# Batch 0's scores taken straight from its fp32 projections, its head sums on TensorE, and a written-out order for the first six periods

**Profile.** The page is one execution under the profiler, slowest core; times in us unless marked ns, Lnnn a source line. Parts: engine busy times, 40 slices in busy tenths (PEclk is TensorE's granted clock), DMA queues, the critical chain, the costliest instruction groups (busy, mean ns, idle before and its releaser), DMA issues.

```text
span 220.3 us, 4773 instructions
## 1 busy us (share of the span) xinstructions
PE 192.9 (88%) x1648; PEld 168.3 (76%) x1648; DVE 168.0 (76%) x445; ACT 133.0 (60%) x317; POOL 123.6 (56%) x143
## 2 busy tenths in 40 slices
PE   0545746859989999999999999999999999999994
PEld 0224524429968997999799979997999799789993
DVE  4377488878987888888888888889899988546532
ACT  2112566665867686669666976677566676544541
POOL 4435599999689538652966296629663874010000
PEclk9999998875999999999999999999999999999999
DMA  6777997563402323332323232323000000000000
GB/s 178 212 190 213 229 341 217 147 191 97 142 4 95 98 71 95 100 98 74 95 95 98 71 98 88 104 76 95 3 0 27 0 3 1 24 3 1 24 3 24
DMA packets 22055, 20.52 MB, mean 93 GB/s; under 512 B 1904, under 2 KB 20368, under 8 KB 22032
## 3 DMA queue, kind: packets, MB, share of 16 engines
q1 hardware_dynamic: 19280, 18.75, 29.7%
q10 hardware_dynamic: 2752, 1.48, 2.7%
HBM read 12.88 MB, written 7.34 MB: 92 GB/s over the span
## 4 chain that ended last, share of the span: by engine, by line
PE 79%; POOL 10%; DMA 4%; issue 2%; DVE 2%; ACT 1%; SPq 1%; DVEq 0%
PE y_ps L378 27%; PE h_ps L366 20%; PE score_ps L306 7%; PE score_ps L316 6%; PE misc_ps L327 6%; POOL quarter_sum L858 4%; POOL half_sum L856 3%; PE misc_ps L287 2%; PE misc_ps L348 2%; DMA q_stack<-q_scratch 2%; DMA x_all<-in_x 2%; PE misc_ps L277 2%; PE score_ps L366 2%; PE misc_ps L335 1%; PE misc_ps L295 1%
## 5 line engine op out<-in xcount | busy, mean ns | idle before, releaser
L531 ACT ACTIVATE hT<-h_ps,b_sb 128x256 f32<-128x256 f32 x118 | 49.5, 470 | 37.7 <-PE h_ps L366 37.6
L378 PE MATMUL y_ps<-w_sb,hT 128*128 128x128 f32 x512 | 68.5, 277 | 0.0
L378 PEld LDWEIGHTS y_ps<-w_sb,hT 128*128 128x128 f32 x512 | 63.6, 191 | 3.5 <-issue 2.0
L856 POOL TENSOR_TENSOR half_sum<-e_sb 128x512 f32<-128x512 f32 x32 | 42.0, 1312 | 35.6 <-ACT e_sb L509 35.1
L687 DVE TENSOR_TENSOR attn<-e_sb,e_rcp 128x1024 f32<-128x1024 f32 x32 | 46.1, 1442 | 5.1 <-ACT e_rcp L516 4.8
L679 DVE TENSOR_REDUCE shift_m<-score_ps 128x128 fp32r<-128x1024 f32 x32 | 38.6, 1209 | 3.4 <-PE score_ps L306 3.4
L858 POOL TENSOR_TENSOR quarter_sum<-half_sum 128x256 f32<-128x256 f32 x32 | 38.1, 1191 | 2.5
L366 PE MATMUL h_ps<-x1T_hi,w_lo 128*128 128x256 f32 x118 | 38.0, 322 | 1.2 <-issue 1.1
L509 ACT ACTIVATE e_sb<-score_ps 128x1024 f32<-128x1024 f32 x32 | 32.8, 1025 | 9.6 <-PE score_ps L316 9.5
L747 DVE SCALAR_TENSOR_TENSOR acc<-y_ps,gates,acc 128x128 f32<-128x128 f32 x96 | 29.0, 344 | 8.0 <-PE y_ps L378 6.6
L366 PE MATMUL h_ps<-x1T_lo,w_hi 128*128 128x256 f32 x118 | 33.4, 283 | 0.0
(11 more groups left out here) (89 smaller groups left out, 247.3 us busy)
## 6 DMA issues: line engine op xcount, KB each, us to landing
k_scratch<-k_parts SPq DMA_DIRECT2D x16, 256.0 KB, 2.6
k_stack<-k_scratch SPq DMA_DIRECT2D x16, 256.0 KB, 3.8
q_stack<-q_scratch SPq DMA_DIRECT2D x32, 128.0 KB, 2.7
q_scratch<-q_parts SPq DMA_DIRECT2D x8, 256.0 KB, 2.2
w_sb<-in_w SPq DMA_DIRECT2D x1, 1024.0 KB, 8.2
out_y<-y_out SPq DMA_DIRECT2D x8, 128.0 KB, 1.8
x_all<-in_x ACTq DMA_DIRECT2D x1, 768.0 KB, 6.3
ctxT<-in_ctx_t SPq DMA_DIRECT2D x1, 640.0 KB, 5.6
```

What stands on the lines that cost most here:

```text
L378: mm = nc.tensor.matmul(y_ps[:, j % 2, t * D:(t + 1) * D], hT[:, j % 2, c, t * P:(t + 1) * P], w2_sb[:, e * HC + c, :], start=(c == 0), st ...
L531: op = nc.scalar.activation(hT[:, j % 2, c, :], hidden(j)[:, c * S:(c + 1) * S], ACT.Relu, bias=b1_sb[:, e * HC + c:e * HC + c + 1])
L856: nc.gpsimd.tensor_tensor(half_sum[:], e[:, 0:HQ // 2], e[:, HQ // 2:HQ], ALU.add).then_inc(sum_step, 1)
```

**Timings so far.**

| | before |
|---|---|
| time, median of 3 runs | 222.73 us (222.69 to 223.34) |
| profiled execution | 222.06 us |
| its span | 220.3 us |
| PE busy | 192.9 us (88%) |
| DVE busy | 168.0 us (76%) |
| ACT busy | 133.0 us (60%) |
| POOL busy | 123.6 us (56%) |
| granted TensorE clock, mean | 0.977 |
| one unit's sum on GpSimd in the chain of waits | 27.07 to 30.51 us, 3.4 us |

**Computes.**

```python
x = x + xattn(layernorm(x), ctx, ctx)
x = x + ffn(layernorm(x))
# xattn: b=8, s=256, d=128, 8 heads of 16
scores = einsum('bhqd,bhkd->bhqk', q, k) / sqrt(16)
attn = softmax(scores, axis=1)            # over the heads
ctx = einsum('bhqk,bhkd->bhqd', attn, v)  # then W_O
# ffn: 8 experts, hidden 256, the two with the largest logits are gated
logits = einsum('btd,de->bte', x, Wr) + br
h = relu(einsum('btd,edh->bteh', x, W1) + b1)
out = einsum('bte,bteh,ehd->btd', gates, h, W2) + einsum('bte,ed->btd', gates, b2)
```

**Patch.**

- Batch 0 no longer goes through the stacks. Its k is copied whole (k_first). Its q is spread over four heads by a mask (q_wide), and each half of the 128 rows (four heads) gives one fp32 product of 64 rows x 128 keys x 512 columns.
- Batch 0's four sums over heads are eight fp32 products each with the identity as weights, added in PSUM. GpSimd keeps the sums of the other batches.
- The projections and transposes of batches 0 and 1 use the h_ps and y_ps banks, which are free at that time, instead of misc_ps.
- Products of the identity with itself (keep_warm) run ahead of and between the first ones.
- The expert weights w1 and w2 are asked for at other places in the DMA order, and their splits stand elsewhere.
- Each engine has a list of its own (beginning) for what the periods 0 to 5 did. From the sixth period on the loop is as before.

The core of the diff:

```diff
+        def k_bank(b):
+            return h_ps[:, 0:S] if b < 2 else misc_ps[:, S:2 * S]
+
+        def q_bank(b):
+            return y_ps[:, 0, 0:S] if b < 2 else misc_ps[:, 0:S]
+
+        def v_bank(b):
+            return y_ps[:, 1, 0:S] if b < 2 else misc_ps[:, S:2 * S]
...
+            def keep_warm(n):
+                for _ in range(n):
+                    nc.tensor.matmul(score_ps[:, 1, 0:P], ident[:], ident[:], start=True, stop=True, skip_group_check=True)
...
+            def first_scores(u):
+                kt, qt = u // TT, u % TT
+                pe.wait_ge(k_first_made, 1)
+                pe.wait_ge(q_wide_made, qt + 1)
+                wait(pe, exp_made, u - 1)
+                for half in range(2):
+                    rows = slice(64 * half, 64 * half + 64)
+                    mm = nc.tensor.matmul(score_ps[:, u % 2, half * BANK:(half + 1) * BANK], k_first[rows, kt * P:(kt + 1) * P],
+                                          q_wide[rows, qt, :, :], start=True, stop=True, skip_group_check=True)
+                mm.then_inc(scores_done, 1)
...
+            def head_sum(b, u, freed, n):
+                wait(pe, freed, n)
+                pe.wait_ge(exp_made, UNITS * b + u + 1)
+                for h in range(H):
+                    mm = nc.tensor.matmul(h_ps[:, 0:P], ident[:], e_sb[:, u, h * P:(h + 1) * P], start=(h == 0), stop=(h == H - 1))
+                mm.then_inc(pe_sum_made, 1)
...
+            def beginning():
+                project_k(0, None, 0)
+                project_v(0, None, 0)
+                keep_warm(5)
+                transpose_xn(0, None, 0)
+                keep_warm(1)
+                project_q(0, xnT_taken, 1)
+                project_k(1, k_first_made, 1)
+                keep_warm(2)
+                first_scores(0)
+                project_k(2, None, 0)
+                first_scores(1)
+                transpose_xn(1, q_wide_made, 2)
+                subtract_max(0, 0)
+                project_q(1, xnT_taken, 2)
+                subtract_max(0, 1)
+                first_scores(2)
+                head_sum(0, 0, k_lo_made, 1)
+                first_scores(3)
+                subtract_max(0, 2)
+                transpose_xn(2, k_lo_made, 2)
+                head_sum(0, 1, log_made, 1)
+                project_q(2, xnT_taken, 3)
+                subtract_max(0, 3)
+                head_sum(0, 2, log_made, 2)
+                scores(1, 0)
+                head_sum(0, 3, log_made, 3)
+                project_v(1, v_taken, 1)
+                scores(1, 1)
+                subtract_max(1, 0)
+                attend_values(0, q_lo_made, 2)
+                subtract_max(1, 1)
+                project_out(0, heads_taken, 1)
+                project_v(2, x1_made, 1)
+                scores(1, 2)
+                scores(1, 3)
+                transpose_x1n(0, v_taken, 3)
+                subtract_max(1, 2)
+                expert_up(0, 0)
+                scores(2, 0)
+                route(0, x1T_lo_made, 1)
+                expert_up(0, 1)
...
             pe.wait_ge(ident_made, 1)
+            keep_warm(12)
             pe.wait_ge(wq_in, 16)
-            project_k(0)
-            transpose_xn(0)
-            project_q(0)
-            project_k(1)
-            transpose_xn(1)
-            project_q(1)
-            pe.wait_ge(neg_ident_made, 1)
-            pe.wait_ge(small_in, 112)
-            for i in range(2, PERIODS):
+            beginning()
+            for i in range(6, PERIODS):
                 period(i)
...
-                act.wait_ge(sum_made, n + 1)
-                nc.scalar.activation(log_sum[:, u, :], e_sum[:, u, :], ACT.Ln).then_inc(log_made, 1)
+                if summed_on_pe(n):
+                    act.wait_ge(pe_sum_made, n + 1)
+                    nc.scalar.activation(log_sum[:, u, :], h_ps[:, 0:P], ACT.Ln).then_inc(log_made, 1)
+                else:
+                    act.wait_ge(sum_made, n + 1 - PE_SUMS)
...
+            def beginning():
+                take_k_first()
+                take_v(0)
+                take_xnT(0)
+                take_k_hi(1)
+                take_xnT(1)
+                exponentiate(0, 0)
+                take_k_hi(2)
+                take_q_hi(1)
+                exponentiate(0, 1)
+                make_xn(2)
+                invert_sum(0, 0)
+                split_w1(0)
+                take_xnT(2)
+                exponentiate(0, 2)
+                invert_sum(0, 1)
+                split_w1(1)
+                exponentiate(0, 3)
+                take_q_hi(2)
+                invert_sum(0, 2)
...
+            def spread_q(t):
+                dve.wait_ge(q_done, 1)
+                if t == 0:
+                    dve.wait_ge(head_of_made, 1)
+                nc.vector.tensor_tensor(q_wide[:, t, :, :], q_bank(0)[:, t * P:(t + 1) * P].unsqueeze(1).to_broadcast([P, H // 2, P]),
+                                        head_of[:].unsqueeze(2).to_broadcast([P, H // 2, P]), ALU.mult).then_inc(q_wide_made, 1)
...
+            def beginning():
+                dve.wait_ge(x1_in, 16)
+                ln1(TT, 2 * TT, 1)
+                spread_q(0)
+                ln1_end(1, 1)
+                k_lo(1)
+                spread_q(1)
+                head_max(0, 0)
+                head_max(0, 1)
+                dve.wait_ge(x_in, 16)
+                ln1(2 * TT, 3 * TT, 2)
+                k_lo(2)
+                q_lo(1)
+                head_max(0, 2)
+                ln1(3 * TT, 5 * TT, 3)
+                head_max(0, 3)
+                normalize(0, 0)
+                normalize(0, 1)
+                split_wr()
+                q_lo(2)
+                normalize(0, 2)
+                head_max(1, 0)
+                normalize(0, 3)
+                head_max(1, 1)
...
+            def beginning():
+                ln1_rstd_of(TT, 2 * TT, 1)
+                nc.gpsimd.memset(q_stack[:, 0].bitcast(F32), 0.0).then_inc(q_zeroed[0], 1)
+                ln1_rest(2 * TT, 3 * TT, 2)
+                split_w1(0)
+                ln1_rest(3 * TT, 5 * TT, 3)
+                split_w1(1)
+                split_w1(2)
+                split_w1(3)
+                split_w1(4)
+                head_sum(1, 0)
...
-            spill_k(0)
-            spill_q(0)
-            load_k_stack(0)
-            load_q_stack(0)
             spill_k(1)
+            sp.dma_start(w1_sb[:], w1.rearrange("e d h -> d e h")).then_inc(w1_in, 16)
+            load_k_stack(1)
             spill_q(1)
-            load_k_stack(1)
             load_q_stack(1)
+            spill_k(2)
             sp.dma_start(ctxT[:, 3:B, :], ctx_t[3:B].rearrange("b d s -> d b s")).then_inc(ctx_rest_in, 16)
-            for i in range(2, PERIODS):
+            load_k_stack(2)
+            spill_q(2)
+            load_q_stack(2)
+            sp.dma_start(w2_sb[:], w2.rearrange("e (c p) d -> p (e c) d", p=P)).then_inc(w2_in, 16)
+            spill_k(3)
+            load_k_stack(3)
+            for i in range(4, PERIODS):
                 period(i)
             for k in range(2):
```

More of the change, by code:

```diff
@@ L337, in project_out, with gated_b2 @@
                 mm.then_inc(wo_done, 1)
-            def gated_b2(b):
+            def gated_b2(b, freed, n):
+                if b == 0:
+                    pe.wait_ge(small_in, 112)
+                wait(pe, freed, n)
                 pe.wait_ge(gatesT_made, b + 1)
[L341 to L344, removed]
                 for t in range(TT):
@@ L390, in period @@
                 if there(g):
-                    transpose_x1n(g)
+                    transpose_x1n(g, *((xnT_taken, g + 4) if there(g + 3) else (b2_added, g)))
                 if there(old):
@@ L442, in period @@
                     expert_up(g, 5)
-                    gated_b2(g)
+                    gated_b2(g, *((k_lo_made, g + 4) if there(g + 4) else (x1_made, g + 2) if there(g + 1) else (gatesT_made, g + 1)))
                     expert_down(g, 4)
+            def beginning():
[40 more added lines that the diff above has]
+                expert_up(0, 1)
+                subtract_max(1, 3)
+                project_k(3, logits_made, 1)
+                expert_down(0, 0)
+                expert_up(0, 2)
+                scores(2, 1)
+                subtract_max(2, 0)
+                expert_up(0, 3)
+                subtract_max(2, 1)
+                transpose_xn(3, k_lo_made, 3)
+                scores(2, 2)
+                expert_down(0, 1)
+                project_q(3, xnT_taken, 4)
+                expert_up(0, 4)
+                attend_values(1, q_lo_made, 3)
+                expert_down(0, 2)
+                gated_b2(0, heads_taken, 2)
+                scores(2, 3)
+                subtract_max(2, 2)
+                project_out(1, b2_added, 1)
+                expert_down(0, 3)
+                expert_up(0, 5)
+                project_k(4, x1_made, 2)
+                expert_down(0, 4)
+                scores(3, 0)
+                expert_up(0, 6)
+                expert_down(0, 5)
```

(195 more changed lines are left out.)

217 lines of the change are left out of this document (100 added, 117 removed).

**Outcome.** Run time went down by 5.4%.

The changed kernel takes 211.19 us (median of 4 runs, 210.26 to 213.89), the kernel before 223.03 us in the same comparison. The medians are 11.8 us apart. The longest run, 213.89 us, was a disturbed one, and such runs are left out of every ratio: the ratio here is 0.9455, 95% interval 0.9411 to 0.9498, which is 12.2 us less. The profiled execution took 210.83 us with a span of 209.0 us.

What follows compares the result with a forecast made beforehand. TensorE was taken as the limit from the first expert on, so its start sets the time: 12 us earlier - 2.5 moved work - 1 new waits + 1.4 clock = about 10 us gained, likeliest 212.5 us, range 206.5 to 218 us.

Steps and rivals of the forecast that it cites:

- the work pushed behind it: Full TensorE stretch from the first expert on: work moved there reduces the gain from the earlier start.
- the round trip through DRAM: Batch 0's parts, query product's end to stacks' landing: 8.4 us removed, scores starting near 12 us instead of 19.5.
- 13.8 us that leave the chain: Batch 0's four GpSimd sums, 3.4 us a unit, leave the chain before the first expert.
- near 39.5 us: Start of the first expert: forecast near 39.5 us instead of 51.4, 12 us earlier.
- 27 us of TensorE work at full rate: Before the first expert: about 27 us of TensorE work counted from 12 us, with stalls for batch 1's stacks.
- the 1.8 us that I took for them: Batch 0's fp32 scores: eight products of 512 columns estimated at 0.9 us each, 7 us in all.
- 2.5 us of work moved there: Behind the first expert's start: two score units and a projection move there, some 2.5 us.
- 1 us of new waits: Allowance of 1 us for new waits in the ramp, taken off the gain.
- 1.4 us back from the clock: First 8.6 us of the full stretch, clock granted 0.84: about 1.4 us back if TensorE has been busy.
- 212.5: Whole kernel: likeliest forecast time 212.5 us, range 206.5 to 218 us, chance of faster 0.94.
- The rival in which late expert weights hold every engine behind the fixed order: Beginning: batch 1's stacks and expert weights land late, first expert no earlier, 232 us; chance of slower 0.04.
- The 232 us named for this rival: Whole kernel: time if the first expert starts no earlier and 12 us of added products count in full.

**Why the prediction was right, and which of its terms were off.**

The main cause: TensorE is full from the first expert product to the end, and the change lets that product start at 39.06 us instead of 51.36 us. What follows is a stretch of nearly fixed length, 169.94 us after the change and 168.94 us before. The span fell by 12.3 - 1.0 = 11.3 us, the median by 11.8 us (ratio 0.9455).

| kernel | first expert, us | from there to the end, us | ratio to before |
|---|---|---|---|
| before | 51.36 | 168.9 | 1 |
| the change | 39.06 | 169.9 | 0.9455 |
| its sums back on GpSimd | 44.80 | 170.0 | 0.9714 |
| its fp32 scores back to stacks | 44.94 | 170.4 | 0.9758 |
| both back | 50.87 | 170.0 | 1.0042 |
| the change without products on the identity | 38.24 | 172.9 | 0.9578 |

In the rows with a part put back, GpSimd does the sums ahead of its splits of the expert weights, and w1 is asked for early. The kernels with stacks have twelve more products on the identity while TensorE waits for the stacks.

Where the first microseconds go, by four events of batch 0 (us from the start of the span):

| kernel | first scores | fourth sum ends | attention product starts | first expert |
|---|---|---|---|---|
| before | 19.47 | 37.40 | 39.77 | 51.36 |
| the change | 10.93 | 28.92 | 30.92 | 39.06 |
| its sums back on GpSimd | 10.89 | 31.68 | 34.22 | 44.80 |
| its fp32 scores back to stacks | 19.47 | 34.80 | 36.80 | 44.94 |
| both back | 18.79 | 38.11 | 40.67 | 50.87 |

Point by point:

- The prediction had the time move by how early the first expert starts, less the work pushed behind it. This held: in the kernels with the written order the rest takes 169.9 to 170.4 us wherever it starts, and 172.9 us only in the kernel where the clock fell behind that start.
- It had the round trip through DRAM and the sums on GpSimd both leave the chain. Putting one back costs 5.88 us of start for the round trip and 5.74 us for the sums, and putting both back costs 11.81 us, so the two costs add.
- The round trip costs less than the 8.5 us by which the first scores come later. Part of it is that a unit of stacked scores takes 0.47 us at full clock and one in fp32 1.06 us. Another part is that with the change TensorE waits 1.09 us ahead of batch 1's first score product, which needs that batch's stacks and stands ahead of batch 0's fourth sum, and with the stacks back it does not.
- The sums were read as 13.8 us that leave the chain. Before, batch 0's four sums took 13.0 us of it (24.43 to 37.40 us), and two sums of batch 1 followed. With the change the same stretch takes 12.0 us, as TensorE needs 1.8 to 2.0 us a unit and does other work between. So from the first scores to the fourth sum both kernels take about 18 us. Of the 12.3 us of earlier start, 8.5 are there at the first scores, 0.3 arise between the first scores and the attention product, and 3.5 lie behind the start of the attention product.
- The price of the sums is not that of the engine alone. With them back on GpSimd, some 3.3 us of later start lie ahead of the attention product. Steps of a layer norm and a wait for them, 2.6 us in all, stand there between the first and the second sum. Another 2.4 us lie behind, where the granted clock was 0.73 instead of 1.00 and the attention product took 3.64 us instead of 1.93. How much of this a better order on GpSimd or a full clock would give back was not measured. A kernel in which GpSimd did the sums and TensorE kept its 32 products for them, unread, did not answer it, as the clock fell there, too (216.0 us with and without these products).
- The written order with its banks and products on the identity gains nothing when both parts are back in these forms: 223.91 us, 1.0042 of the time before (0.9994 to 1.009). It does not follow that the order is worth nothing in the change. Before, a score unit (1.19 us) and the router (1.07 us) stood between the input of the first expert and its product, and the change does them behind it. With both back, the stretch from the start of the attention product to the first expert took 10.2 us at a granted clock of 0.77, and 11.6 us at 0.79 before, so there the order is 1.4 us quicker, and 1.1 us of it come back in the longer full stretch (170.0 against 168.9 us). In the change the same stretch took 8.1 us at 1.00. What the order is worth in all stays open, as the sums on GpSimd, too, stand in another order there than before.
- The first expert was put near 39.5 us. It was 39.06 us, but the count behind it was not right. I took 27 us of TensorE work at full rate to be the limit. The trace has 23.85 us of it in 28.13 us, as a unit's fp32 scores cost 1.06 us and not the 1.8 us that I took for them. In the last 10 us TensorE waits for batch 0's own path, which I had not priced: sum, inverse, multiplication, attention product, output projection, layer norm, transposition and split, handed from engine to engine. Two misses of opposite sign met, and that is luck.
- For the stretch behind the first expert the prediction counted 2.5 us of work moved there, 1 us of new waits and 1.4 us back from the clock, 2.1 us net against the gain. This lump was mis-sized: the stretch grew by 1.0 us in all. Its TensorE busy time grew by 1.45 us and its idle time fell from 4.2 to 3.8 us, so new waits did not come. One score unit moved behind, not two. This makes up for most of the 1.3 us between 212.5 and 211.19 us.
- The clock: granted 0.84 in the first 8.6 us of the full stretch before, 1.00 now. Without the products on the identity the kernel took 213.22 us, 2.7 us more than with them by the ratios, so these are a part of the gain. In the trace they buy a clock that stays up at the first experts, not an earlier first expert. One execution without them took 213.24 us at a mean clock of 1.00, so this account is not shown to be the whole.
- The rival in which late expert weights hold every engine behind the fixed order was real, though the change steers clear of it. With the stacks back and w1 asked for behind them, ScalarE sat 4.86 us for w1 and the first expert started 4.8 us later than with w1 asked for early. With the splits of w1 also between GpSimd's sums the kernel took 231.53 us, 1.0414 of before. The 232 us named for this rival are no confirmation: 12 us on top of 222.7 us are 235 us.

**What to carry to other kernels.**

Where an engine is full from some point to the end, look for the chain that leads to its first full instruction, and price a change of the beginning by the start of that instruction alone; added work on the full engine was free here while it still waited. Serial pieces of such a chain add up, so each can be priced by putting it back alone, if the granted clock is compared as well: here 2.4 of 5.7 us lay where it had fallen. When you put a piece back into a fixed order, look at what your own order puts in front of the next piece: here splits of the expert weights between the sums made 9.7 us out of 5.7, and a late weight load 10.6 out of 5.9.

**What the runs showed of the hardware that was not expected.**

Two fp32 products of 64 rows each, on different halves of the array, ran side by side. One unit of scores, two products of 512 columns in four records of 0.59 to 0.69 us, took 1.06 us on the chain, and the durations of the four add up to some 2.5 us. The Trainium skill, "TensorE: Matmul & The Clock Gate", Part 3, says that products on different row groups run concurrently in the array. The trace agrees.

Of an instruction of GpSimd and a multiplication of two tensors on VectorE, the one that starts later is the longer for it. GpSimd's second step of a sum takes 0.73 us alone and about 1.59 us when it starts beside such a multiplication. The instructions of GpSimd and VectorE in the kernel with the sums on GpSimd ahead of the splits, from their timelines:

```profile
18.36 0.74 POOL L1150 TENSOR_TENSOR quarter_sum<-half_sum 128x256 f32<-128x256 f32 x1
...
20.73 1.25 POOL L1136 TENSOR_TENSOR ln_neg<-ln_mv,minus_one 128x4 f32<-128x4 f32 x1
...
28.20 1.27 POOL L1148 TENSOR_TENSOR half_sum<-e_sb 128x512 f32<-128x512 f32 x1
29.55 1.59 POOL L1150 TENSOR_TENSOR quarter_sum<-half_sum 128x256 f32<-128x256 f32 x1
```

```profile
20.70 1.21 DVE L907 TENSOR_TENSOR attn<-e_sb,e_rcp 128x1024 f32<-128x1024 f32 x1
...
28.96 1.59 DVE L907 TENSOR_TENSOR attn<-e_sb,e_rcp 128x1024 f32<-128x1024 f32 x1 [0.71 <-ACT e_rcp L649]
```

At 20.70 us the multiplication starts first and takes 1.21 us. GpSimd's small instruction at 20.73 us takes 1.25 us, where its like took 0.20 us in the kernel with the splits between the sums. At 28.96 us the multiplication starts while GpSimd's first step still runs (to 29.47 us) and takes 1.59 us. The second step starts at 29.55 us, while the multiplication runs (to 30.55 us), and takes 1.59 us as well. In the kernel before, the median of this step over its 32 instructions was 1.588 us, after the change 0.737 us over 28. The Trainium skill, "SBUF — State Buffer", section "SBUF: two separate sides", says that a VectorE instruction with two SBUF inputs and a GpSimd instruction that reads SBUF take turns under an exclusive lock, the later one waiting for the whole of the other. These rows agree: each time it is the later one that is longer.

The clock can fall late. Without the products on the identity TensorE was busy 4.5 us of the first 10 (8.0 with them) and nearly alike afterwards. The granted clock stayed at 1.00 up to 30 us, was 0.95 from 30 to 40 us and 0.71 from 40 to 50 us, where one down product of an expert took 1.54 us instead of 0.89 us. TensorE had been waiting 1.4 us at the longest in the ten microseconds ahead of the fall. In the change the stretch from 30 to 40 us has fewer busy microseconds (6.97 against 7.50) and nothing fell. The two levels are 1.2 and 2.4 GHz. The Trainium skill, "TensorE: Matmul & The Clock Gate", Part 1, says that the gate is set by how busy the array has been recently. The kernel with the splits between the sums fits that: TensorE was busy 4.4 and 2.6 us in two stretches of 10 us, and the clock was 0.66 and 0.65 there. The late fall without the identity products does not plainly, and what decides it stays open.

The clock that the view shows is not to be trusted in the first microseconds. Without the products on the identity it says 1.00 for the first 10 us, and yet the query product took 1.19 us there and 0.67 us with them. In the kernel before, it says 1.00 as well, and the same product took 1.23 us.
